# A two-tile tower kernel: the order of the tiles' steps in each slot

## The chip, the cores and the metric

The kernel runs on eight cores of one Trainium2 chip; each core takes one of eight sequences of 256 tokens, and no core talks to another. The metric is the device time of the slowest core, in microseconds.

## The reference

An embedding of four context tokens is followed by a tower of four layers, of width 128, and by a quantised feed-forward block. The part that matters here is the tower:

```python
def body(h, p):
    l1w, l1b, pr, pi, lr, li, scl, l2w, l2b, w1, b1_, w2, b2_ = p
    y = jax.nn.silu(layernorm(h, l1w, l1b))
    y = sconv(y, pr + 1j * pi, lr + 1j * li)       # p[t] = phazor ** t, along the sequence
    h = h + y * scl
    y = layernorm(h, l2w, l2b)
    y = jax.nn.silu(jnp.einsum('bld,fd->blf', y, w1) + b1_)
    y = jnp.einsum('blf,df->bld', y, w2) + b2_
    return (h + y, None)
...
h = h + attn(_layernorm(h))                        # Win, four layers of body, layernorm, Wout
h = h + ffn(_layernorm(h))                         # int8 scales for gate, up and down
```

## The kernel before

Each core cuts its 256 tokens into two tiles of 128, with the tokens on the partitions; the residual of a tile stays in a PSUM bank. Engines are programmed one by one, each with its own order of instructions, and semaphores join them. The four layers are run as slots: an even slot n holds the convolution of tile 0 in layer n/2 and the MLP of tile 1 in the layer before, an odd slot the MLP of tile 0 and the convolution of tile 1 in one layer. A step begins with a layer norm: statistics and the weighted, centred rows on VectorE, a power of -1/2 on GpSimd, and a matmul ("turn") with the diagonal of deviations, which transposes and scales at once, onto a bias put into the bank before. Tile 1's scans start from the carry of tile 0's, and both tiles share the banks of the turns and of the up product. The slots up to 1 are woven into the embedding, slot 8 into the last norm and the output product.

Of the kernel before, what the change touches and what calls it, by code (L numbers as in the profile page):

```python
# [32 lines left out]
def tower_kernel(nc, d, out):  # L33
# [22 lines left out]
    def ln_conv(l):  # L56
        return 1 + 2 * l

    def ln_mlp(l):
        return 2 + 2 * l  # L60

    ctx = ExitStack()
    with ctx:
# [124 lines left out]
        def s(name, t=None):  # L188
            return S[name] if t is None else S[name, t]
# [15 lines left out]
        def phases(n):  # L205


            c = m = None
            for t in TILE:
                l, phase = divmod(n - LAG * t, 2)  # L210
                if 0 <= l < LAYERS:
                    c, m = (c, (t, l)) if phase else ((t, l), m)
            return c, m
# [29 lines left out]
        def _(pool):  # L243
# [35 lines left out]
            def rstd(t, n):  # L279

                pool.wait_ge(s("ln_aggr", t), n + 1)
                g.tensor_tensor(rs[:, t, :], mv[:, t, 1:2], half_exp[:, 0:1], ALU.pow).then_inc(s("ln_rstd", t), 1)  # L282
# [6 lines left out]
            def conv_sine(t, l):  # L289
                pool.wait_ge(s("y_done", t), l + 1)  # L290
                g.tensor_tensor(sy[:, t, :], y[:, t, :], rot[:, 1, l, :], ALU.mult).then_inc(s("sy_done", t), 1)  # L291

            def slot(c, m, c_first):
                if c_first:
                    rstd(c[0], ln_conv(c[1]))
                if m:
                    rstd(m[0], ln_mlp(m[1]))
                if c:
                    if not c_first:
                        rstd(c[0], ln_conv(c[1]))  # L300
                    conv_sine(*c)

            g.memset(half_exp[:, :], -0.5).then_inc(s("const_pool"), 1)
            g.memset(bias_rows[:, :].bitcast(F32), 0.0).then_inc(s("zeros_ready"), 1)
# [23 lines left out]
            rstd(1, ln_conv(0))  # L328
            conv_sine(1, 0)
            for n in range(FIRST_STEADY, LAST_SLOT):  # L330
                slot(*phases(n), n == FIRST_STEADY)
                if n == FIRST_STEADY:
                    for dst, name in ((wg, "wg"), (wu, "wu"), (wd, "wd")):
                        g.dma_start(dst[:, :, :], d[name]).then_inc(s(f"loaded_{name}"), 16)
# [12 lines left out]
                        .then_inc(s("oo_done", t), 1)  # L347

            _, (t_last, l_last) = phases(LAST_SLOT)
            rstd(t_last, ln_mlp(l_last))  # L350
            rstd(0, LN_LAST)
            rstd(1, LN_LAST)
            head_shift(0)
            head_shift(1)
# [5 lines left out]
        def _(act):  # L360
# [12 lines left out]
            def mlp_input(t, l):  # L373
                act.wait_ge(s("turn3_done", t), l + 1)
                a.copy(z[:, t, :], psum[:, BANK_TURN3, 0:P]).then_inc(s("z_done", t), 1)  # L375

            def hidden(t, l):
                for h in range(2):
                    act.wait_ge(s("w1_done", t), 2 * l + h + 1)
                    a.activation(hid[:, t, h * 2 * P:(h + 1) * 2 * P], psum[:, BANK_W1 + h, 0:2 * P],  # L380
                                 ACT.Silu).then_inc(s("hid_done", t), 1)

            def slot(c, m, c_first):
                if c_first:
                    conv_silu(*c)
                if m:
                    mlp_input(*m)
                if c and not c_first:
                    conv_silu(*c)
                if m:  # L390
                    hidden(*m)

            act.dma_start(cols[:, :, :], d["cols"]).then_inc(s("loaded_cols"), 16)
            act.dma_start(spread[:, 0, :], d["rows"]).then_inc(s("loaded_spread"), 16)
# [22 lines left out]
            conv_silu(0, 0)  # L417
            embed(1)
            mlp_input(0, 0)
            hidden(0, 0)  # L420
            conv_silu(1, 0)
            for n in range(FIRST_STEADY, LAST_SLOT):
                slot(*phases(n), n == FIRST_STEADY)

            def last_input(t):
                act.wait_ge(s("turned_last", t), 1)
                a.copy(hn_t[:, t, :], psum[:, BANK_LAST[t], 0:P]).then_inc(s("hn_copied", t), 1)
# [40 lines left out]
                    .then_inc(s("i_rounded", t), 1)  # L468

            _, m = phases(LAST_SLOT)  # L470
            mlp_input(*m)
            last_input(0)
            hidden(*m)
            last_input(1)
            head_norm(0)
            copy_h1(0)
# [16 lines left out]
        def _(pe):  # L493
# [52 lines left out]
            def norm_bias(bank, bias):  # L546

                t_.matmul(psum[:, bank, 0:P], ident[:, :], bias.to_broadcast([P, P]), start=True, stop=False,  # L548
                          skip_group_check=True)
# [6 lines left out]
            def conv_bias(t, l):  # L556

                if turns:
                    pe.wait_ge(s("y_done", turns[-1][0]), turns[-1][1] + 1)
                turns.append((t, l))  # L560
                norm_bias(BANK_TURN1, ln1_b[:, l:l + 1])

            def conv_turn(t, l):
                pe.wait_ge(s("norm1_done", t), 2 * l + 2)
                scaled_turn(BANK_TURN1, n1, t).then_inc(s("turn1_done", t), 1)
# [21 lines left out]
            def mlp_turn(t, l):  # L587
                pe.wait_ge(s("norm2_done", t), 2 * l + 2)
                scaled_turn(BANK_TURN3, n2, t).then_inc(s("turn3_done", t), 1)

            def mlp_up(t, l):
                pe.wait_ge(s("z_done", t), l + 1)
                for k in range(KF):
                    last = t_.matmul(psum[:, BANK_W1 + k // 2, k % 2 * P:(k % 2 + 1) * P], w1[:, l, k * P:(k + 1) * P], z[:, t, :],  # L594
                                     start=False, stop=True, skip_group_check=True)
                    if k % 2:
                        last.then_inc(s("w1_done", t), 1)
# [11 lines left out]
                if h:  # L609
                    last.then_inc(s("w2_done", t), 1)  # L610

            def slot(c, m, c_first):
                if m:
                    if m[0] == 0:
                        pe.wait_ge(loaded_layer[m[1]], 32)
                    mlp_biases(*m)
                    norm_bias(BANK_TURN3, ln2_b[:, m[1]:m[1] + 1])
                if c:
                    conv_bias(*c)
                if c_first:  # L620
                    conv_turn(*c)
                if m:
                    mlp_turn(*m)
                if c and not c_first:
                    conv_turn(*c)
                if m:
                    mlp_up(*m)
                if c_first:
                    conv_add(*c)
                if m:  # L630
                    mlp_down(*m, 0)
                if c and not c_first:
                    conv_add(*c)
                if m:
                    mlp_down(*m, 1)

            pe.wait_ge(s("consts_ready"), 1)
            pe.wait_ge(s("loaded_ident"), 16)
# [31 lines left out]
            pe.wait_ge(s("summed", 1), 2)  # L670
            pe.wait_ge(loaded_layer[0], 32)
            mlp_biases(0, 0)
            mlp_up(0, 0)
            seed(1)
            conv_bias(1, 0)
            conv_turn(1, 0)
            mlp_down(0, 0, 0)
            mlp_down(0, 0, 1)
            conv_add(1, 0)
            def output_seed(t, q):  # L680

# [7 lines left out]

            for n in range(FIRST_STEADY, LAST_SLOT):  # L690

                if n >= LAST_SLOT - 4:
                    output_seed(0, n - LAST_SLOT + 4)
                slot(*phases(n), n == FIRST_STEADY)

            def last_turn(t):
                pe.wait_ge(s("norm3_done", t), 1)
# [43 lines left out]
                last.then_inc(s("down_done", t), 1)  # L741

            _, m = phases(LAST_SLOT)
            output_seed(1, 0)
            output_seed(1, 1)
            mlp_biases(*m)
            norm_bias(BANK_TURN3, ln2_b[:, m[1]:m[1] + 1])
            mlp_turn(*m)
            last_turn(0)
            mlp_up(*m)  # L750
            pe.wait_ge(s("loaded_wout"), 16)
            output_product(0, 0)
            mlp_down(*m, 0)
            mlp_down(*m, 1)
            output_product(0, 1)
            output_seed(1, 2)
            output_seed(1, 3)
            last_turn(1)
# [26 lines left out]
        def _(dve):  # L785
# [162 lines left out]
            def conv_stats(t, l):  # L948
                dve.wait_ge(s("w2_done", t), l) if l else dve.wait_ge(s("hres_ready", t), 1)
                stats(t, ln_conv(l), conv_src(t, l))  # L950
# [47 lines left out]
            def conv_norm(t, l):  # L998
                deviation(t, ln_conv(l), "norm1_done")

            def slot(c, m, c_first):
                if m and not c_first:
                    mlp_stats(*m)
                if c:
                    conv_stats(*c)
                    aggregate(c[0], ln_conv(c[1]), 1)
                if m and c_first:
                    mlp_stats(*m)
                    conv_centred(*c)
                    conv_norm(*c)  # L1010
                    mlp_centred(*m)
                elif m:
                    mlp_centred(*m)
                    if c:
                        conv_centred(*c)
                if m:
                    mlp_norm(*m)
                if c:
                    if not c_first:
                        conv_norm(*c)  # L1020
                    conv_scan(*c)


            v.memset(minus_ones[:, :], -1.0).then_inc(s("consts_ready"), 1)
            v.memset(round_up, ROUND_UP)
# [52 lines left out]
            conv_norm(1, 0)  # L1078
            conv_scan(1, 0)
            for n in range(FIRST_STEADY, LAST_SLOT):  # L1080
                slot(*phases(n), n == FIRST_STEADY)

            def last_stats(t):
                dve.wait_ge(s("w2_done", t), LAYERS)
# [98 lines left out]
                            .then_inc(s("o2_done", t), 1)  # L1183

            _, m = phases(LAST_SLOT)
            mlp_stats(*m)
            last_stats(0)
            mlp_centred(*m)
            last_centred(0)
            mlp_norm(*m)  # L1190
            last_norm(0)
            head_stats(0, 0)
            last_stats(1)
            last_centred(1)
# [100 lines left out]
```

## Time and profile before

| what | before |
|---|---|
| median of three runs | 122.65 us (121.62 to 123.05) |
| the profiled execution's own time | 122.79 us |
| its span on the slowest core (core 5) | 121.0 us |
| spans of the eight cores | 116.6 to 121.0 us |
| busy TensorE, VectorE, ScalarE, GpSimd | 88.2, 83.8, 34.8, 40.4 us |
| chain of work that ended last | TensorE 42%, VectorE 33%, issue 11%, DMA 7% |

The span is a little shorter than the time of its execution. Busy time overlaps between engines. The chain of waits is followed back from the last instruction to what released each step; its shares are of the span. In the profile PE is TensorE, PEld its weight load, DVE VectorE, ACT ScalarE, POOL GpSimd, and L282 is line 282 of the kernel before.

### The profile page before, as it was taken

The page shows a single profiled execution, that of the slowest core. Times are in us where ns is not written, and L with a number is a line of the kernel's source. Part 1 is how long each engine was busy: PE and PEld are TensorE (multiplying, and loading weights), DVE is VectorE, ACT ScalarE, POOL GpSimd, SP SyncE. Part 2 cuts the span into 40 slices and gives each one's busy share as a digit, 9 for nine tenths or more (in the row PEclk, how much of TensorE's full clock was granted, in tenths as well). Part 3 has the DMA queues.
Part 4 walks back from the last instruction along what each step waited for, and adds up shares of the span by engine and source line. Part 5 has one row for each costly group of instructions (what it writes and reads, how often), then busy time and mean ns, then how long its engine had stood idle before and what let it go on. Part 6 is the DMA issues. An engine that isn't in the chain of part 4 may idle for free.

```text
span 121.0 us, 1520 instructions; the slowest of 8 cores (116.6 to 121.0 us)
## 1 busy us (share of the span) xinstructions
PE 88.2 (73%) x494; PEld 63.1 (52%) x494; DVE 83.8 (69%) x293; ACT 34.8 (29%) x76; POOL 40.4 (33%) x62
## 2 busy tenths in 40 slices
PE   0398527996639996889999999999815961978440
PEld 0382106983229985668887887886403430343110
DVE  1659379329998259866696776736499998938881
ACT  0009803000003040403224041230557823664200
POOL 7788602045753333731423313221205000000250
PEclk9999995589985599999999999999999599589999
DMA  1299999998875600099999940000000000000045
GB/s 27 40 287 236 233 347 299 371 341 253 298 199 118 206 27 0 3 163 154 152 154 130 214 84 0 5 0 0 0 0 0 0 0 0 0 0 8 0 157 190
DMA packets 5769, 14.20 MB, mean 117 GB/s; under 512 B 1536, under 2 KB 1792, under 8 KB 5376
## 3 DMA queue, kind: packets, MB, share of 16 engines
q0 software_dynamic: 1584, 7.34, 28.1%
q1 hardware_dynamic: 3456, 6.69, 17.3%
q10 hardware_dynamic: 720, 0.06, 0.5%
q8 instruction: 4, 0.07, 0.2%
q14 instruction: 5, 0.04, 0.1%
HBM read 16.16 MB, written 1.05 MB: 142 GB/s over the span
## 4 chain that ended last, share of the span: by engine, by line
PE 42%; DVE 33%; issue 11%; DMA 7%; ACT 3%; SPq 1%; POOL 1%; DVEq 0%
DMA win<-in_win 7%; PE psum L594 7%; PE psum L607 6%; PE psum L534 5%; PE psum L553 5%; PE psum L722 4%; DVE amax L1113 4%; PE psum L571 4%; PE psum L514 3%; DVE part L1107 2%; DVE n L925 2%; DVE part L1103 2%; DVE st_row L915 2%; PE psum L548 2%; DVE mv L920 2%
## 5 line engine op out<-in xcount | busy, mean ns | idle before, releaser
L282 POOL TENSOR_TENSOR rs<-mv,half_exp 128x1 f32<-128x1 f32 x22 | 13.1, 602 | 38.6 <-DVE mv L920 38.5
L607 PE MATMUL psum<-w,hid 128*128 128x128 f32 x64 | 9.9, 285 | 0.0
L594 PE MATMUL psum<-z,w 128*128 128x128 f32 x64 | 9.3, 288 | 0.5 <-ACT z L375 0.4
L553 PE MATMUL psum<-rdiag,n 128*128 128x128 f32 x36 | 7.8, 317 | 2.3 <-DVE rdiag L931 2.0
L346 POOL TENSOR_TENSOR part<-part,h 128x512 f32<-128x512 f32 x2 | 2.5, 1268 | 20.8 <-DVE part L1178 20.8
L722 PE MATMUL psum<-wg,q_t 128*128 128x512 bf16 x16 | 6.4, 574 | 3.5 <-ACT q_t L451 3.5
L375 ACT COPY z<-psum 128x128 f32<-128x128 f32 x8 | 2.1, 266 | 23.4 <-PE psum L553 23.4
L607 PEld LDWEIGHTS psum<-w,hid 128*128 128x128 f32 x64 | 8.2, 191 | 1.3 <-ACT hid L380 1.3
L248 POOL DMA_INDIRECT part<-in_tok_table,tok_rows x8 | 7.9, 991 | 2.6 <-issue 2.6
L594 PEld LDWEIGHTS psum<-z,w 128*128 128x128 f32 x64 | 7.7, 191 | 1.9 <-ACT z L375 1.8
L507 PE MATMUL psum<-part,ident 128*128 128x512 f32 x16 | 7.7, 605 | 0.9 <-issue 0.6
L553 PEld LDWEIGHTS psum<-rdiag,n 128*128 128x128 f32 x36 | 5.6, 195 | 4.1 <-DVE rdiag L931 3.5
L291 POOL TENSOR_TENSOR sy<-y,rot 128x128 f32<-128x128 f32 x8 | 4.3, 534 | 9.7 <-ACT y L371 8.3
L380 ACT ACTIVATE hid<-psum 128x256 f32<-128x256 f32 x16 | 6.1, 384 | 4.6 <-PE psum L594 4.1
L957 DVE TENSOR_TENSOR cy<-y,rot 128x128 f32<-128x128 f32 x8 | 2.9, 359 | 6.0 <-ACT y L371 6.0
L643 PE MATMUL psum<-ident,cols 128*128 128x128 f32 x16 | 3.4, 398 | 5.0 <-DMA lnl<-in_lnl 5.0
L525 PE MATMUL psum<-ident,h 128*128 128x128 f32 x16 | 3.7, 412 | 4.3 <-DVE h L904 4.3
L915 DVE BATCH_NORM_STATS2 st_row<-psum 128x6 f32<-128x128 f32 x16 | 4.7, 297 | 3.0 <-PE psum L571 2.0
L534 PE MATMUL psum<-win,x_t 128*128 128x128 f32 x32 | 6.2, 372 | 0.0
L711 PE MATMUL psum<-ident_half,part 128*128 128x128 f16 x32 | 3.2, 258 | 3.9 <-ACT part L445 3.2
L711 PEld LDWEIGHTS psum<-ident_half,part 128*128 128x128 f16 x32 | 2.7, 122 | 6.3 <-issue 4.9
L534 PEld LDWEIGHTS psum<-win,x_t 128*128 128x128 f32 x32 | 5.9, 284 | 0.2 <-ACT x_t L367 0.2
(163 smaller groups left out, 208.0 us busy)
## 6 DMA issues: line engine op xcount, KB each, us to landing
w<-in_w SPq DMA_DIRECT2D x8, 256.0 KB, 7.4
wg<-in_wg POOLq DMA_DIRECT2D x1, 1024.0 KB, 10.4
wu<-in_wu POOLq DMA_DIRECT2D x1, 1024.0 KB, 17.2
wd<-in_wd POOLq DMA_DIRECT2D x1, 1024.0 KB, 21.5
out<-part SPq DMA_DIRECT2D x4, 256.0 KB, 2.1
win<-in_win SPq DMA_DIRECT2D x1, 512.0 KB
wout<-in_wout SPq DMA_DIRECT2D x1, 512.0 KB, 10.3
inv_g<-in_inv_gate SPq DMA_DIRECT2D x1, 512.0 KB, 11.3
```

Source lines behind the costliest of these rows:

```text
L248: g.indirect_dma_start(part[t][k][:, :], None, d["tok_table"].rearrange("k r v -> (k r) v"), bass.IndirectOffsetOnAxis(ap=tok_rows[:, t * ...
L282: g.tensor_tensor(rs[:, t, :], mv[:, t, 1:2], half_exp[:, 0:1], ALU.pow).then_inc(s("ln_rstd", t), 1)
L380: a.activation(hid[:, t, h * 2 * P:(h + 1) * 2 * P], psum[:, BANK_W1 + h, 0:2 * P], ACT.Silu).then_inc(s("hid_done", t), 1)
L507: last = t_.matmul(psum[:, PAIR_FIRST[t] + h, :], ident[:, :], half(part[t][k][:, :], h), start=start, stop=stop, skip_group_check=True)
L534: last = t_.matmul(residual(t), x_t[:, t, k * P:(k + 1) * P], win[:, k, :], start=(k == 0), stop=(k == KV - 1))
L553: return t_.matmul(psum[:, bank, 0:P], src[:, t, :], rdiag[:, t, :], start=False, stop=True, skip_group_check=True)
L571: last = t_.matmul(residual(t), src[:, t, :], diag[:, l, :], start=False, stop=False, skip_group_check=True)
L594: last = t_.matmul(psum[:, BANK_W1 + k // 2, k % 2 * P:(k % 2 + 1) * P], w1[:, l, k * P:(k + 1) * P], z[:, t, :], start=False, stop=True, ...
L607: last = t_.matmul(residual(t), hid[:, t, k * P:(k + 1) * P], w2[:, l, k, :], start=False, stop=(l == LAYERS - 1 and k == KF - 1), skip_gr ...
L711: last = t_.transpose(halves((PAIR_U if m else PAIR_G) + k // 4)[:, (k % 4) * P:(k % 4 + 1) * P], rounded_halves(xs[m][t][:, :], k), ident ...
L722: last = t_.matmul(psum[:, (BANK_UP if m else BANK_GATE)[t], :], q_t[m][t][:, k * P:(k + 1) * P], (wu if m else wg)[:, k, :], start=(k == ...
L915: v.bn_stats(st_row[:, t, 0:2, :], src).then_inc(s("ln_stats", t), 1)
```

## The change

In an even slot each engine now takes every step of tile 0's convolution ahead of tile 1's MLP, in an odd slot tile 0's MLP ahead of tile 1's convolution; before, only slot 2 took the convolution first. VectorE finishes a tile's norm before it takes the other tile's statistics. The second norm's deviations are scaled on ScalarE in even slots. The up product is in two halves, in odd slots with the convolution's turn of tile 1 between them. The biases of the next slot's turns are put into their banks within the slot before, and the seeds of the output product are moved. In slot 8 the last norm of tile 0 comes first, and both output products of tile 0 come ahead of tile 1's up product.

```diff
 # GpSimd
             def slot(c, m, c_first):
                 if c_first:
                     rstd(c[0], ln_conv(c[1]))
-                if m:
                     rstd(m[0], ln_mlp(m[1]))
-                if c:
-                    if not c_first:
-                        rstd(c[0], ln_conv(c[1]))
-                    conv_sine(*c)
+                else:
+                    rstd(m[0], ln_mlp(m[1]))
+                    rstd(c[0], ln_conv(c[1]))
+                conv_sine(*c)
...
-                slot(*phases(n), n == FIRST_STEADY)
+                slot(*phases(n), n % 2 == 0)
...
 # ScalarE
+            def mlp_deviation(t, l):
+                act.wait_ge(s("ln_rstd", t), ln_mlp(l) + 1)
+                a.activation(rdiag[:, t, :], ident[:, :], ACT.Copy, scale=rs[:, t, :]).then_inc(s("norm2_done", t), 1)
+
             def slot(c, m, c_first):
                 if c_first:
                     conv_silu(*c)
-                if m:
+                    mlp_deviation(*m)
                     mlp_input(*m)
-                if c and not c_first:
+                    hidden(*m, 0)
+                    hidden(*m, 1)
+                else:
+                    mlp_input(*m)
+                    hidden(*m, 0)
                     conv_silu(*c)
-                if m:
-                    hidden(*m)
+                    hidden(*m, 1)
...
 # TensorE
-            def slot(c, m, c_first):
-                if m:
-                    if m[0] == 0:
-                        pe.wait_ge(loaded_layer[m[1]], 32)
+            def slot(c, m, c_first, q):
+
+                next_c, next_m = phases(2 * c[1] + LAG * c[0] + 1)
+                if m[0] == 0:
+                    pe.wait_ge(loaded_layer[m[1]], 32)
+                if c_first:
+                    if q is not None:
+                        output_seed(0, q)
+                    conv_turn(*c)
                     mlp_biases(*m)
-                    norm_bias(BANK_TURN3, ln2_b[:, m[1]:m[1] + 1])
-                if c:
-                    conv_bias(*c)
-                if c_first:
+                    mlp_turn(*m)
+                    mlp_up(*m, 0)
+                    mlp_up(*m, 1)
+                    norm_bias(BANK_TURN3, ln2_b[:, next_m[1]:next_m[1] + 1])
+                    conv_bias(*next_c)
+                    conv_add(*c)
+                    mlp_down(*m, 0)
+                    mlp_down(*m, 1)
+                else:
+                    mlp_biases(*m)
+                    mlp_turn(*m)
+                    mlp_up(*m, 0)
                     conv_turn(*c)
-                if m:
-                    mlp_turn(*m)
-                if c and not c_first:
-                    conv_turn(*c)
-                if m:
-                    mlp_up(*m)
-                if c_first:
+                    mlp_up(*m, 1)
+                    norm_bias(BANK_TURN3, ln2_b[:, next_m[1]:next_m[1] + 1])
+                    mlp_down(*m, 0)
+                    mlp_down(*m, 1)
+                    if next_c:
+                        conv_bias(*next_c)
+                    if q is not None:
+                        output_seed(0, q)
                     conv_add(*c)
-                if m:
-                    mlp_down(*m, 0)
-                if c and not c_first:
-                    conv_add(*c)
-                if m:
-                    mlp_down(*m, 1)
...
             _, m = phases(LAST_SLOT)
+            last_turn(0)
             output_seed(1, 0)
-            output_seed(1, 1)
             mlp_biases(*m)
-            norm_bias(BANK_TURN3, ln2_b[:, m[1]:m[1] + 1])
             mlp_turn(*m)
-            last_turn(0)
-            mlp_up(*m)
             pe.wait_ge(s("loaded_wout"), 16)
             output_product(0, 0)
+            output_product(0, 1)
+            mlp_up(*m, 0)
+            mlp_up(*m, 1)
+            output_seed(1, 1)
             mlp_down(*m, 0)
             mlp_down(*m, 1)
-            output_product(0, 1)
...
 # VectorE
+            def conv_stats_all(t, l):
+                conv_stats(t, l)
+                aggregate(t, ln_conv(l), 1)
+                conv_centred(t, l)
+
             def slot(c, m, c_first):
-                if m and not c_first:
+                if c_first:
+                    conv_stats_all(*c)
+                    conv_norm(*c)
                     mlp_stats(*m)
-                if c:
-                    conv_stats(*c)
-                    aggregate(c[0], ln_conv(c[1]), 1)
-                if m and c_first:
+                    mlp_centred(*m)
+                else:
                     mlp_stats(*m)
-                    conv_centred(*c)
+                    mlp_centred(*m)
+                    mlp_norm(*m)
+                    conv_stats_all(*c)
                     conv_norm(*c)
-                    mlp_centred(*m)
-                elif m:
-                    mlp_centred(*m)
-                    if c:
-                        conv_centred(*c)
-                if m:
-                    mlp_norm(*m)
-                if c:
-                    if not c_first:
-                        conv_norm(*c)
-                    conv_scan(*c)
+                conv_scan(*c)
...
             _, m = phases(LAST_SLOT)
+            last_stats(0)
+            last_centred(0)
+            last_norm(0)
             mlp_stats(*m)
-            last_stats(0)
             mlp_centred(*m)
-            last_centred(0)
             mlp_norm(*m)
-            last_norm(0)
             head_stats(0, 0)
```

## Rows read from the trace of the kernel before

**Rows 1.** Windows, slots 5 and 6: length, busy us (instructions) by engine, clock, DMA.

```profile
62.26:72.56 10.30, 10.16 (x73) 8.35 (x72) 7.45 (x31) 2.62 (x8) 3.28 (x6) 1.00 0.82 146
```

**Rows 2.** Timeline, slots 5 and 6: start us, duration us, engine, line, operation, operands.

```profile
62.26 0.30 DVE L915 BATCH_NORM_STATS2 st_row<-psum 128x6 f32<-128x128 f32 x1
...
62.87 1.08 POOL L282 TENSOR_TENSOR rs<-mv,half_exp 128x1 f32<-128x1 f32 x2 [2.25 <-DVE mv L920]
...
63.97 0.85 PE L553 MATMUL psum<-rdiag,n 128*128 128x128 f32 x4
...
64.81 1.16 PE L594 MATMUL psum<-z,w 128*128 128x128 f32 x8
...
65.16 0.29 DVE L957 TENSOR_TENSOR cy<-y,rot 128x128 f32<-128x128 f32 x1 [0.89 <-ACT y L371]
...
67.41 0.30 DVE L915 BATCH_NORM_STATS2 st_row<-psum 128x6 f32<-128x128 f32 x1 [0.60 <-PE psum L571]
```

**Rows 3.** Chain that ended last, tile 1's last statistics: start us, us, what.

```profile
83.33 0.31 DVE st_row L915
```

More of the change, by code:

```diff
@@ L349, in _ @@
             _, (t_last, l_last) = phases(LAST_SLOT)
+            rstd(0, LN_LAST)
             rstd(t_last, ln_mlp(l_last))
-            rstd(0, LN_LAST)
             rstd(1, LN_LAST)
@@ L375, in mlp_input, with hidden @@
                 a.copy(z[:, t, :], psum[:, BANK_TURN3, 0:P]).then_inc(s("z_done", t), 1)
[L377 to L381, printed above, removed]
+            def hidden(t, l, h):
+                act.wait_ge(s("w1_done", t), 2 * l + h + 1)
+                a.activation(hid[:, t, h * 2 * P:(h + 1) * 2 * P], psum[:, BANK_W1 + h, 0:2 * P],
+                             ACT.Silu).then_inc(s("hid_done", t), 1)
+            def mlp_deviation(t, l):
+                act.wait_ge(s("ln_rstd", t), ln_mlp(l) + 1)
+                a.activation(rdiag[:, t, :], ident[:, :], ACT.Copy, scale=rs[:, t, :]).then_inc(s("norm2_done", t), 1)
             def slot(c, m, c_first):
@@ L419, in _ @@
             mlp_input(0, 0)
-            hidden(0, 0)
+            hidden(0, 0, 0)
+            hidden(0, 0, 1)
             conv_silu(1, 0)
             for n in range(FIRST_STEADY, LAST_SLOT):
-                slot(*phases(n), n == FIRST_STEADY)
+                slot(*phases(n), n % 2 == 0)
             def last_input(t):
@@ L470, in _ @@
             _, m = phases(LAST_SLOT)
+            last_input(0)
             mlp_input(*m)
-            last_input(0)
-            hidden(*m)
+            hidden(*m, 0)
+            hidden(*m, 1)
             last_input(1)
@@ L589, in mlp_turn, with mlp_up @@
                 scaled_turn(BANK_TURN3, n2, t).then_inc(s("turn3_done", t), 1)
-            def mlp_up(t, l):
-                pe.wait_ge(s("z_done", t), l + 1)
-                for k in range(KF):
+            def mlp_up(t, l, h):
+                if h == 0:
+                    pe.wait_ge(s("z_done", t), l + 1)
+                for k in range(h * KF // 2, (h + 1) * KF // 2):
                     last = t_.matmul(psum[:, BANK_W1 + k // 2, k % 2 * P:(k % 2 + 1) * P], w1[:, l, k * P:(k + 1) * P], z[:, t, :],
@@ L672, in _ @@
             mlp_biases(0, 0)
-            mlp_up(0, 0)
+            mlp_up(0, 0, 0)
+            mlp_up(0, 0, 1)
             seed(1)
@@ L678, in _ @@
             mlp_down(0, 0, 1)
+            norm_bias(BANK_TURN3, ln2_b[:, 0:1])
+            conv_bias(0, 1)
             conv_add(1, 0)
@@ L690, in _ @@
             for n in range(FIRST_STEADY, LAST_SLOT):
-                if n >= LAST_SLOT - 4:
-                    output_seed(0, n - LAST_SLOT + 4)
-                slot(*phases(n), n == FIRST_STEADY)
+                slot(*phases(n), n % 2 == 0, n - LAST_SLOT + 4 if n >= LAST_SLOT - 4 else None)
             def last_turn(t):
@@ L1080, in _ @@
             for n in range(FIRST_STEADY, LAST_SLOT):
-                slot(*phases(n), n == FIRST_STEADY)
+                slot(*phases(n), n % 2 == 0)
             def last_stats(t):
```

## Prediction

> In slots 2 to 8 nothing is saturated for long. A two-slot stretch takes 10.30 us in which VectorE is busy for 7.45 us, and TensorE's 10.16 us include its pipeline's latencies; the clock is granted in full [rows 1]. What bounds it is latency through engines that run in order.
>
> Taken alone, a norm leads from its statistics to its turn in about 1.45 us: statistics 0.30, aggregation 0.20, one of the two powers of 1.08 on GpSimd, deviations 0.20, handovers. From the turn to the rotated product it is 1.2 us, from there to the next statistics 2.25 us, from a turn to the up product 0.84 us [rows 2]. So tile 0 alone would need about 4.5 us for a convolution and 4.6 us for its MLP, 9.1 us a layer.
>
> The new order doesn't reach that. In an odd slot VectorE must finish tile 1's scans before it takes tile 0's statistics, about 3.9 us after the MLP turn; the convolution's turn follows at 5.35 us. In an even slot tile 1's statistics now wait for tile 0's whole norm, so its MLP turn comes 1.5 us after tile 0's, its up product at 7.7, and tile 0's convolution add, queued behind that and two norm biases, at 9.0 instead of 7.45. The next MLP turn comes at 11.05 us: 0.75 us more per layer, and 1.7 us over two and a half layers. In the last slot the MLP of tile 1 waits for the last norm of tile 0 and for both output products, about 1.5 us more. VectorE's head of tile 0 still comes behind tile 1's last statistics, at 83.33 us before [rows 3], so all of it reaches the end: 122.65 + 1.7 + 1.5, less 0.3 for biases moved ahead, is 125.5 us.
>
> It would be faster if tile 1's work really fits into tile 0's waits: 9.1 us a layer, three times 1.2 us gained, 119 us.
>
> I predict 125.5 us, range 122.3 to 127.6; faster 0.16, same 0.14, slower 0.70.

## The result, and the profile after

The changed kernel is slower.

| what | before | after |
|---|---|---|
| median time, ten runs each | 123.11 us (121.62 to 124.34) | 129.81 us (128.86 to 131.35) |
| ratio after / before, 95% interval | | 1.0548 (1.0490 to 1.0606) |
| span of the slowest core, profiled execution | 121.0 us | 127.6 us |
| tower: first copy of z to tile 1's last statistics | 41.0 to 41.2 us on the eight cores | 45.4 us on core 1, 47.0 to 47.7 on the others |
| of it, slot 7's copy of z to tile 1's last statistics, core 1 | 8.54 us | 10.75 us |

z is the turned input of an MLP, which ScalarE copies out of PSUM once in each of the slots 1 to 8. In some executions the cores of one die run at a lower clock and take longer, as cores 6 and 7 did in the profiled one after: its steps are read below from cores 0, 1 and 2, and the six of the ten runs after without this have a median of 129.34 us. The page is that of core 6; these are its span, its busy times and the row of TensorE's granted clock, in tenths and in 40 slices of 3.2 us:

```profile
span 127.6 us, 1514 instructions; the slowest of 8 cores (124.4 to 127.6 us)
...
PE 89.4 (70%) x488; PEld 65.9 (52%) x494; DVE 84.2 (66%) x290; ACT 35.8 (28%) x79; POOL 40.2 (31%) x62
...
PEclk9999965799855995599999999999999599689998
```

TensorE's and VectorE's busy times are 1.2 and 0.4 us from those before, while the span grew by 6.6: the time went into waits. The two slices with 5 between 48 and 54 us lie in the tower's slots, where the row before has only 9.

The stretch that answers to [rows 1], on core 0 after: from tile 0's MLP statistics in slot 5 to those in slot 7, in the same columns (length, busy us and instructions of PE, PEld, DVE, ACT and POOL, then clock and DMA).

```profile
62.10:73.37 11.27, 9.36 (x72) 8.12 (x72) 7.68 (x29) 2.95 (x9) 3.18 (x6) 1.00 0.42 66
```

11.27 us instead of 10.30, with TensorE busy for 0.80 us less and VectorE for 0.23 us more: the two slots wait longer, and the work in them is about the same. The clock is granted in full here. The Trainium skill, page "Trainium Kernel Development and Optimization", section "Performance Expectations", calls matmul busy time a bad metric for how close a kernel is to roofline, because matmuls are pipelined; the trace agrees, since nearly the same matmuls, 73 before and 72 after, show as busy for 10.16 us before and for 9.36 after.

What filled the stretch is shown by the chain of waits on core 0 after, through the same two slots (start us, us, what; rows of under 0.1 us and some between are left out). It holds the lines that answer to [rows 2].

```profile
62.10 0.31 DVE st_row L932
...
62.71 0.56 POOL rs L282
...
63.63 0.50 PE psum L560 x2
...
64.47 0.73 PE psum L602 x4
...
65.61 0.22 ACT y L370
...
65.85 0.30 DVE cy L974
...
67.30 0.20 DVE vi L989
67.50 0.22 DVE st_row L932
...
68.02 0.56 POOL rs L282
...
68.89 0.22 DVE st_row L932
...
69.41 0.56 POOL rs L282
...
69.99 0.41 ACT rdiag L383
...
70.44 0.50 PE psum L560 x2
...
71.28 1.16 PE psum L602 x8
72.44 0.45 PE psum L555 x4
72.89 0.46 PE psum L578 x4
...
73.37 0.31 DVE st_row L932
```

The chain passes from one tile to the other and back. Tile 0's MLP norm leads to its turn (63.63), its copy and first up product (64.47); ScalarE then takes tile 1's y (65.61), and VectorE tile 1's scans to 67.50. Only then come tile 0's statistics for the convolution (67.50) and the power (68.02). Tile 1's statistics follow at 68.89, behind tile 0's deviations, with a power of their own (69.41), the scaling on ScalarE (69.99) and the turn (70.44). Tile 1's up product and two norm biases on TensorE stand ahead of tile 0's convolution add (72.89), and that add releases the next statistics.

Slot 8 on core 0 after, from the same view, up to the line that answers to [rows 3]: tile 0's last turn, tile 1's MLP turn, both output products of tile 0 (1.72 us), tile 1's up product, and its last statistics.

```profile
80.22 0.49 PE psum L560 x2
...
81.61 0.49 PE psum L560 x2
82.09 1.72 PE psum L721 x4
83.81 0.89 PE psum L602 x8
...
86.18 0.31 DVE st_row L932
```

### The profile page after: what moved, and what is told of

It reads as the page before. It is cut to its first block, busy times and chain, and to the rows that moved or that the text cites. A ratio compares the mean times of both kernels' runs of the same rounds, so it can differ in the third digit from the quotient of the medians.

```text
span 127.6 us, 1514 instructions; the slowest of 8 cores (124.4 to 127.6 us)
## 1 busy us (share of the span) xinstructions
PE 89.4 (70%) x488; PEld 65.9 (52%) x494; DVE 84.2 (66%) x290; ACT 35.8 (28%) x79; POOL 40.2 (31%) x62
## 4 chain that ended last, share of the span: by engine, by line
DVE 35%; PE 34%; POOL 9%; ACT 6%; issue 6%; DMA 6%; DVEq 0%; POOLq 0%
PE psum L602 7%; DMA part<-in_tok_table,tok_rows 6%; PE psum L541 4%; POOL rs L282 4%; PE psum L560 4%; PE psum L739 4%; DVE amax L1126 4%; PE psum L532 3%; PE psum L521 3%; POOL part L248 2%; DVE ur L981 2%; DVE mv L937 2%; DVE st_row L932 2%; PE psum L615 2%; DVE part L1120 2%
## 5 line engine op out<-in xcount | busy, mean ns | idle before, releaser
L560 PE MATMUL psum<-rdiag,n 128*128 128x128 f32 x36 | 8.9, 330 | 5.9 <-DVE rdiag L948 3.4
L602 PE MATMUL psum<-z,w 128*128 128x128 f32 x64 | 10.6, 305 | 2.3 <-ACT z L374 2.1
L602 PEld LDWEIGHTS psum<-z,w 128*128 128x128 f32 x64 | 8.9, 208 | 4.2 <-ACT z L374 3.7
L739 PE MATMUL psum<-wg,q_t 128*128 128x512 bf16 x15 | 5.9, 558 | 3.7 <-ACT q_t L457 3.7
L370 ACT ACTIVATE y<-psum 128x128 f32<-128x128 f32 x8 | 2.2, 277 | 16.3 <-PE psum L560 16.2
L948 DVE TENSOR_SCALAR rdiag<-ident,rs 128x128 f32<-128x128 f32 x15 | 4.2, 278 | 3.3 <-POOL rs L282 3.3
L555 PE MATMUL psum<-cols,ident 128*128 128x128 f32 x32 | 6.2, 302 | 0.0
```

What stands on the lines that cost most here:

```text
L560: return t_.matmul(psum[:, bank, 0:P], src[:, t, :], rdiag[:, t, :], start=False, stop=True, skip_group_check=True)
L739: last = t_.matmul(psum[:, (BANK_UP if m else BANK_GATE)[t], :], q_t[m][t][:, k * P:(k + 1) * P], (wu if m else wg)[:, k, :], start=(k == ...
```

## The experiments

Each is the changed kernel with the edit shown; times are medians. The kernel before took 123.46 us beside the first four, 123.13 beside the last two.

### Even slots' norms interleaved again

```diff
 # ScalarE, even slots
-                    mlp_deviation(*m)
 # VectorE, even slots
-                    conv_stats_all(*c)
-                    conv_norm(*c)
+                    conv_stats(*c)
+                    aggregate(c[0], ln_conv(c[1]), 1)
                     mlp_stats(*m)
+                    conv_centred(*c)
+                    conv_norm(*c)
                     mlp_centred(*m)
+                    mlp_norm(*m)
```

> In even slots VectorE takes tile 1's statistics right behind tile 0's aggregation, ahead of tile 0's centring and deviations, and scales tile 1's deviations itself; all else as in the changed kernel. If the series of the two norms on VectorE costs the time (theory A), tile 1's MLP turn comes 0.77 us earlier in each even slot, two slots take about 10.5 us instead of 11.27, and the kernel about 127.5 us instead of 129.8. If TensorE's queue is what holds tile 0's convolution add back (theory B), the add follows its up product as before and the time stays within 0.5 us of 129.8.

Measured: 125.44 us, 1.0175 times before (1.0034 to 1.0317). The chain of waits of core 2 in this run, from slot 5's MLP statistics to slot 7's. Tile 1's statistics (66.54) start 0.89 us after tile 0's, which are off the chain at 65.65 in the timeline, and no longer wait for tile 0's deviations; then come the two turns and tile 0's next statistics.

```profile
60.33 0.31 DVE st_row L931
...
66.54 0.31 DVE st_row L931
...
67.55 0.49 PE psum L559 x2
...
68.26 0.32 PE psum L559 x2
...
71.01 0.31 DVE st_row L931
```

The MLP turn of tile 1 now comes 0.54 us behind tile 0's turn (68.09 in the timeline, of which the chain shows only the part from 68.26, and 67.55), where it was 1.50 us after (70.44 and 68.94, in the timeline of core 0): 0.96 us earlier, and not 0.77. The two slots take 10.68 us, within 0.2 us of what theory A gave, and theory B's 129.8 us falls. The gain in time, 4.4 us against the 129.81 and 3.9 against the 129.34, is larger than the 2.3 that A gave: the tower is 43.2 to 43.4 us on all eight cores, 2.1 us less than on core 1 after, where the clock held; beyond that, the clock falls on no core between slots 1 and 8, and the last store lands earlier (below).

### Tile 0's convolution add first on TensorE

```diff
                     mlp_turn(*m)
+                    conv_add(*c)
                     mlp_up(*m, 0)
                     mlp_up(*m, 1)
                     norm_bias(BANK_TURN3, ln2_b[:, next_m[1]:next_m[1] + 1])
                     conv_bias(*next_c)
-                    conv_add(*c)
```

> In even slots TensorE adds tile 0's convolution ahead of tile 1's up product; all else as in the changed kernel. Theory B, that the place in TensorE's queue costs the time, expects tile 0's next statistics 1.2 us earlier in each of three even slots, 126.2 us. Theory A, that tile 1's late norm costs it, expects TensorE to be busy with tile 1's down product and the biases when tile 0's next turn is ready, a gain of at most 0.4 us per pair of slots, 128.7 us.

Measured: 128.01 us, 1.0423 times before (1.0282 to 1.0564). Two slots take 10.88 us, 0.39 less than the 11.27 after, as theory A said and far from the 1.2 of theory B in each even slot; the tower takes 44.3 us on the two cores where the clock held. TensorE's queue has a share of about 1.1 us in the whole tower; with the add first, 3.1 us over the kernel before stay.

### Slot 8 in its old order

```diff
 # TensorE; GpSimd, ScalarE and VectorE likewise
-            last_turn(0)
             output_seed(1, 0)
+            output_seed(1, 1)
             mlp_biases(*m)
             mlp_turn(*m)
+            last_turn(0)
-            pe.wait_ge(s("loaded_wout"), 16)
-            output_product(0, 0)
-            output_product(0, 1)
             mlp_up(*m, 0)
             mlp_up(*m, 1)
-            output_seed(1, 1)
+            pe.wait_ge(s("loaded_wout"), 16)
+            output_product(0, 0)
             mlp_down(*m, 0)
             mlp_down(*m, 1)
+            output_product(0, 1)
```

> Slot 8 alone back in its old order on all engines: tile 1's MLP norm and up product ahead of tile 0's last norm's and output products' parts. From the up product's wait of 1.7 us for both output products, and the later norm, the stretch from slot 8's copy of z to tile 1's last statistics should go from 4.05 to 3.4 us and the stretch before it from 6.70 to about 5.4: 2.0 us off the tower, 127.8 us. If tile 0's earlier head gave any of it back, the gain would be smaller.

Measured: 128.35 us (127.99 to 129.17). The chain of waits of core 2 in this run, slot 8 from tile 1's turn to its last statistics:

```profile
82.28 0.49 PE psum L560 x2
...
83.21 1.07 PE psum L602 x8
84.28 0.86 PE psum L721 x2
...
86.18 0.31 DVE st_row L932
```

From the turn to the last statistics it is 3.90 us, where it was 4.57 after (81.61 to 86.18): the up product no longer waits for 1.72 us of output products, though 0.86 us of them now stands ahead of the down product. Between the copies of z in slots 7 and 8 it is 6.13 instead of 6.70 us. Together 1.24 us, where 2.0 was expected: the stretch from slot 7's copy to slot 8's shrank by 0.57 and not by 1.3, and before it was 5.17. The head gave nothing back: from the start of tile 1's last statistics to VectorE's end it is 33.5 to 34.8 us on the eight cores, where it was 34.6 to 35.1 after. The tower is 45.7 to 46.5 us, as the clock fell in it on all eight cores; how much of the 1.24 us reached the time, the spread of the four runs doesn't tell.

### TensorE's waits filled with spare matmuls

```diff
+            def idle_fill(n, slot_no=2):
+                if slot_no <= 5:
+                    for _ in range(n):
+                        t_.matmul(psum[:, 7, 0:P], bias_ones[:, :], bias_rows[:, 0:P], start=True, stop=True,
+                                  skip_group_check=True)
...
+                    idle_fill(6 if q is None else 3, n)
                     conv_turn(*c)
                     mlp_biases(*m)
+                    idle_fill(6, n)
                     mlp_turn(*m)
+                    idle_fill(3, n)
                     mlp_up(*m, 0)
```

In odd slots 2 and 3 of them stand ahead of the MLP's turn and up product, in slot 1 four ahead of the convolution add.

> Spare matmuls into an unused PSUM bank, 2 to 6 of about 0.1 us each, stand in TensorE's queue where it waits in slots 1 to 5; they add work and nothing to the output. If TensorE's clock falls in slots 2 to 4 because TensorE idles there (theory C), the fall is gone from most cores, the tower takes 45.4 to 46 us instead of 47.0, and the kernel 128.3 to 128.8 us. If the clock falls for another reason, the fall stays and the kernel is the same or up to 0.5 us slower.

Measured: 129.01 us, 1.0492 times before (1.0362 to 1.0623), and a tower of 45.4 to 45.6 us on all eight cores: the fall of the clock is gone from every one. First core 0 of the changed kernel, the 4.5 us before slot 2's up product and the 3.5 us from it on; then the same two stretches of core 0 in this run. Columns as in the windows above: the second number is TensorE's busy time, the third from the end its granted clock.

```profile
42.50:47.00 4.50, 2.38 (x17) 1.62 (x15) 3.91 (x14) 0.69 (x3) 2.13 (x4) 1.00 0.09 32
47.30:50.80 3.50, 3.50 (x18) 3.44 (x19) 0.70 (x6) 0.77 (x2) 0.85 (x2) 0.55 0.87 133
```

```profile
44.00:48.50 4.50, 3.33 (x36) 2.73 (x34) 3.91 (x14) 0.68 (x2) 2.10 (x5) 1.00 0.03 6
48.80:52.30 3.50, 3.39 (x31) 3.19 (x31) 1.75 (x10) 0.77 (x2) 1.44 (x3) 1.00 0.89 145
```

The same wait holds 2.38 us of matmuls after and 3.33 us here. After it, the granted clock is 0.55, so mostly at the lower of its two levels (1.2 GHz instead of 2.4), and the up product takes 1.76 us; here it stays at 1.00. The Trainium skill, page "TensorE: Matmul & The Clock Gate", section "What's actually happening", says that a gate halves the array's clock by how busy the array has been of late; these rows agree. Of the 1.6 us of the tower, 0.3 (against the 129.34) to 0.8 us (against the 129.81) reached the time. In the trace, on core 6, which ended last, the clock was low longer in the head, and VectorE's work ended 35.9 us after tile 1's last statistics, against 34.6 to 35.1 on the cores after.

### The scaling alone back on VectorE

```diff
 # ScalarE, even slots
-                    mlp_deviation(*m)
 # VectorE, even slots
                     mlp_stats(*m)
                     mlp_centred(*m)
+                    mlp_norm(*m)
```

> The changed kernel with one thing put back: in even slots VectorE, not ScalarE, scales tile 1's deviations, behind its centring; the order of the two norms stays changed. It splits the run that put back both. Theory A, that the series of the norms is the cost, expects a tower only 0.3 to 0.5 us shorter than the changed kernel's 47.0 us (45.4 where the clock holds). The rival, that the scaling on ScalarE (0.40 us there, 0.28 on VectorE) with its later start is the cost, expects the 2.1 us of that run. If the last store's later landing (3.5 us from VectorE's end to the end of the span, against 2.6 before) hangs on where the scaling stands, it is back at 2.6 us. Theory A's time: about 128.4 us.

Measured: 129.81 us (128.67 to 130.29). Two slots take 11.35 us, and the tower is no shorter (47.0 to 47.9 us): the rival falls, and so does the small gain that theory A gave, since VectorE's own scaling begins as late, behind tile 1's power (on core 1 the power ends at 73.17 and the scaling starts at 73.20). This kernel and that of the first run differ in the order of the norms alone, and the first run's took about 4 us less, without a fall of the clock in its tower. The store's part of the expectation holds: from VectorE's end to the end of the span it is 2.5 to 2.9 us on all cores, where it is 3.5 to 3.7 after. The DMA view of core 2 after, for the last 4 us (queue: packets, MB, share; then the last store: issues, KB, us to landing), and then that of core 2 in this run:

```profile
q1 hardware_dynamic: 229, 0.40, 27.1%
q14 instruction: 1, 0.01, 1.1%
...
out<-part SPq DMA_DIRECT2D x1, 256.0 KB, 3.2
```

```profile
q1 hardware_dynamic: 398, 0.72, 48.0%
...
out<-part SPq DMA_DIRECT2D x1, 256.0 KB, 2.0
```

After, a packet of the instruction queue falls among those of the last store, which lands in 3.2 us instead of 2.0. In the kernels that scale on VectorE, the one before included, the last such packet comes 9 to 10 us before the end. The Trainium skill, page "DMA: Bandwidth & Descriptors", section "Queues, rings and completion order", names queue row 14 as the runtime's own, for refills among others; the row q14 of the view agrees, its kind being instruction. The time doesn't show this 1.0 us, as the four runs differ by more; what sets the moment of that packet was not tried.

### Norms and slot 8 together

The edits of the first and the third run in one kernel.

> Both parts put back together: the interleaved norms of the even slots with VectorE's scaling, and slot 8 in its old order. If the two are separate costs, the tower is 43.3 less 1.25, 42.0 to 42.2 us, against 41.2 before, no core's clock falls between slots 2 and 8, and the kernel takes 124.2 us, 0.9 us over the kernel before. If the parts overlap, it stays near 125.4.

Measured: 124.89 us, 1.0137 times before (1.0067 to 1.0208). The tower is 41.9 to 42.2 us on all eight cores, as the sum of two separate costs gives, and the clock falls on none between slots 2 and 8. The time is 0.7 us above the expected 124.2. What stays of the tower, 0.9 us over before, is the stretch between the copies of z in slots 7 and 8, 6.13 us against 5.17. The stretches from slot 3's copy to slot 5's and on to slot 7's take 0.17 and 0.38 us more than before (10.47 and 10.68 against 10.30), but from slot 1's to slot 3's it is 0.6 us less (11.3 to 11.5 against 11.9 to 12.1). TensorE's order and the odd slots are still the changed ones: in slot 7 tile 1's turn comes 1.39 us behind tile 0's (74.69 and 73.30 in the timeline of core 7), where it was 0.36 before (74.62 and 74.26 in that of core 5). That this makes the 0.96 us was not tried, as no run put the odd slots back.

## Why the prediction was right in its direction and too small

The forecast was slower, 125.5 us; measured were 129.81 us. The main cause is the one that it named: with all of tile 0's norm ahead of tile 1's statistics on VectorE, the two tiles' norms run one after the other, and two slots take 11.27 us instead of 10.30. With the old interleaving in even slots put back, and the scaling with it, the kernel took 125.44 us, about 4 less; with the scaling alone put back it took 129.81, so the order is what counts. These 4 us hold the fall of TensorE's clock, which was gone too with the interleaving back. A wait of TensorE for its own queue was the rival, and has a part: with tile 0's convolution add put ahead of tile 1's up product two slots took 10.88 us, and the kernel 128.01.

- **The course of a pair of slots, right to within 0.25 us.** Counted from tile 0's MLP turn, the forecast put its next statistics at 3.9 us, its convolution's turn at 5.35, tile 1's up product at 7.7, tile 0's convolution add at 9.0 and the next MLP turn at 11.05. By the timeline of core 0 after they start at 3.79, 5.31, 7.65, 9.10 and 11.28. The Trainium skill, page "TensorE: Matmul & The Clock Gate", section "Architectural detail: the array is 16× 32×32, not 1× 128×128", says that VectorE and ScalarE work through their queues strictly in order; the trace agrees, as tile 1's statistics start right when tile 0's deviations are scaled. One reading was off: the forecast's 1.2 us from a turn to the rotated product count from the other tile's turn, at the start of the same row; from its own turn (64.33 in the timeline before) to the product (65.16) it was 0.83, and only with that do its terms give its 4.5 us for a convolution.
- **0.75 us more per layer, over two and a half layers 1.7 us: a little small.** Two and a half times 0.75 are 1.9. It was 0.97 us in each of two pairs, and nothing from slot 1's copy of z, the turned input of an MLP, to slot 3's (12.10 us after and 12.09 before on core 1, where the clock held in the tower's slots; slot 2 had taken the convolution first before too). From the first copy of z to slot 7's it was 34.64 us after and 32.68 before, 1.96 more.
- **1.5 us for slot 8: too small.** From slot 7's copy of z to tile 1's last statistics it was 10.75 us instead of 8.54, 2.2 more. With slot 8 put back alone, 1.24 us of it went, and the kernel took 128.35 us. The other 0.97 was left out of the sum: tile 1's copy of z in slot 8 came 6.13 us after slot 7's even then, where it was 5.17 before. In slot 7 tile 1's turn stood 1.39 us behind tile 0's, and 0.36 before, so the order of the odd slots is the likely cause; no run put it back.
- **0.3 us back for the biases moved ahead: not shown.** No run moved them alone. The tower without a fall of the clock is longer by 4.2 us (45.39 and 41.22 on core 1), the 2.0 and the 2.2, and whatever they gave back is in these already.
- **The clock granted in full, carried over from the stretch before: wrong.** This is the largest of the steps that failed, a term put at nothing. TensorE waited more, and on seven of eight cores its clock fell to the lower level in slots 2 to 4; their towers took 47.0 us or more instead of 45.4, some 1.6 us. With spare matmuls in the waits of slots 1 to 5 it fell on none of them, the towers took 45.4 to 45.6 us, and the kernel 129.01.
- **The end, taken as unchanged: wrong by 1.0 us.** The last store landed 3.0 to 3.2 us after its issue instead of 2.0 to 2.3, with a packet of the instruction queue among its own; with the scaling of deviations back on VectorE it landed in 2.0 to 2.4.

So 4.2 for the order, where the forecast had 2.9, 1.6 for the clock and 1.0 for the store make 6.8 us, and 6.7 were measured. These are differences of traces; that each reaches the time in full wasn't shown, as the filled waits gave 0.3 to 0.8 us and the earlier store none that can be told from the spread of the runs; that the sum comes so near is in part luck. The strongest rival of the forecast, 119 us if tile 1's work fitted into tile 0's waits, failed in both slots. In the odd one tile 0's chain has to pass through tile 1's scans on VectorE: its statistics came 3.79 us after the turn, straight behind them. In the even one its convolution's add stood behind tile 1's up product on TensorE, 3.79 us after its turn (72.73 and 68.94), where a convolution's add came 2.33 after it before (66.66 and 64.33).

## What to carry to other kernels

Where two chains share engines that work in order, giving one chain every step first need not shorten it: here its next step then stood behind the long step of the other, and short steps that had overlapped (two powers on GpSimd of 0.56 us and their statistics) were paid one after the other. Interleave the short parts of both chains, and follow one period through all queues on paper; here that gave 11.05 us for two slots, and 11.27 were measured. Then ask what the new waits do to TensorE's clock and what else the edit moves, such as the moment of an instruction queue's packet, before the sum is called done.

## What the runs showed of the hardware

- TensorE's clock fell in the tower though no wait there was long: in the 4.5 us ahead of slot 2's up product the longest single one on core 0 was 1.1 us. It fell on seven of eight cores; core 1 kept its clock there and had lost it earlier, between 34 and 41 us. That isn't the reason by itself: core 6 had lost it then too, and lost it again from 48 to 55 us. Why core 1 was spared stays open.
- In the head all eight cores after had two such stretches ahead of the last down products; before, four of eight had the second. With it, VectorE's work ended 34.6 to 35.2 us after tile 1's last statistics, without it 33.5. The slowest core of the profiled execution had it in both kernels, so it explains none of the difference between these two.
- With one packet of 8 KB for instructions among the packets of the last store, VectorE's end was followed by the end of the span 1.0 us later, in all four kernels that scale deviations on ScalarE (3.5 to 4.0 us) and in none of the four that don't (2.5 to 2.9 us).
